# Spreading the inverse sums of the last two units by transposes, and reordering the end of attention

**Profile.** How to read it: one execution, slowest core, us unless ns; L and a number is a source line. 1 busy time by engine, 2 the same in 40 slices (tenths; PEclk the granted TensorE clock), 3 DMA queues, 4 the chain that set the end, 5 groups by cost and what they waited for, 6 DMA issues and landing times.

```text
span 135.8 us, 3210 instructions; the slowest of 8 cores (133.0 to 135.8 us)
## 1 busy us (share of the span) xinstructions
PE 127.2 (94%) x1095; PEld 119.3 (88%) x1095; DVE 101.7 (75%) x285; ACT 114.1 (84%) x250; POOL 99.4 (73%) x74
## 2 busy tenths in 40 slices
PE   7599689999979999999999999999999999999990
PEld 5288468777769999999999999999999999999980
DVE  0476999997536898899767469888786786966782
ACT  4345999995559999989999699999999999999550
POOL 3335399996306999997998598999988899898100
PEclk9999999999999999999999999999999999999998
DMA  5639940044300677776439986666686677200001
GB/s 71 173 55 277 316 171 5 4 127 121 103 0 5 168 179 214 183 187 215 120 99 187 251 310 223 157 207 211 198 252 150 206 186 186 81 0 0 5 0 39
DMA packets 8800, 19.14 MB, mean 141 GB/s; under 512 B 1224, under 2 KB 3024, under 8 KB 8784
## 3 DMA queue, kind: packets, MB, share of 16 engines
q1 hardware_dynamic: 8784, 18.94, 50.2%
HBM read 18.80 MB, written 0.14 MB: 139 GB/s over the span
## 4 chain that ended last, share of the span: by engine, by line
PE 86%; DVE 5%; DMA 3%; ACT 2%; POOL 1%; issue 1%; SPq 0%; DVEq 0%
PE bank L905 16%; PE bank L908 15%; PE bank L906 15%; PE bank L932 7%; PE bank L925 7%; PE bank L926 7%; PE bank L786 5%; PE bank L802 3%; PE bank L724 3%; PE bank L774 3%; DMA w<-in_wts 3%; DVE bank L525 2%; DVE qkpack L470 1%; POOL qhead L202 1%; PE bank L751 1%
## 5 line engine op out<-in xcount | busy, mean ns | idle before, releaser
L290 POOL TENSOR_TENSOR wlo<-wraw,whi 128x768 fp32r<-128x768 f32 (+1 forms) x44 | 80.7, 1838 | 13.2 <-ACT whi L425 11.8
L674 DVE SCALAR_TENSOR_TENSOR bank<-bank,wbias,gact 128x256 f32<-128x256 f32 x84 | 37.3, 488 | 20.5 <-ACT gact L403 20.5
L905 PE MATMUL bank<-xhi,whi 128*128 128x256 f32 x172 | 49.1, 285 | 0.4 <-ACT xhi L368 0.4
L906 PE MATMUL bank<-xhi,wlo 128*128 128x256 f32 x172 | 48.4, 281 | 0.0
L908 PE MATMUL bank<-xlo,whi 128*128 128x256 f32 x172 | 48.4, 281 | 0.0
L403 ACT ACTIVATE gact<-bank,wbias 128x256 f32<-128x256 f32 x88 | 37.3, 485 | 4.2 <-PE bank L908 3.0
L425 ACT ACTIVATE whi<-wraw 128x768 fp32r<-128x768 f32 (+1 forms) x41 | 35.3, 860 | 1.3 <-DMA wraw<-in_wpair 1.2
L905 PEld LDWEIGHTS bank<-xhi,whi 128*128 128x128 f32 x172 | 32.5, 189 | 0.7 <-ACT xhi L368 0.6
L906 PEld LDWEIGHTS bank<-xhi,wlo 128*128 128x128 f32 x172 | 32.4, 188 | 0.0
L908 PEld LDWEIGHTS bank<-xlo,whi 128*128 128x128 f32 x172 | 32.4, 188 | 0.0
L691 DVE TENSOR_TENSOR hlo<-bank,hhi 128x512 fp32r<-128x512 f32 x40 | 27.3, 683 | 0.2
(11 more groups left out here) (122 smaller groups left out, 140.4 us busy)
## 6 DMA issues: line engine op xcount, KB each, us to landing
wraw<-in_wpair SPq DMA_DIRECT2D x40, 384.0 KB, 4.0
wraw<-in_wlast SPq DMA_DIRECT2D x4, 320.0 KB, 3.7
mixb<-shares SPq DMA_DIRECT2D x1, 512.0 KB, 6.1
mask_sb<-in_mask SPq DMA_DIRECT2D x2, 128.0 KB, 3.8
x<-in_x SPq DMA_DIRECT2D x1, 128.0 KB, 2.3
w<-in_wts SPq DMA_DIRECT2D x1, 128.0 KB, 3.7
ctx_sb<-in_ctxT SPq DMA_DIRECT2D x1, 128.0 KB, 3.5
w<-in_wts SPq DMA_DIRECT2D x2, 64.0 KB, 5.6
```

The costliest lines, as they stand in the source:

```text
L290: pool.tensor_tensor(lo[:, 0:w], raw[:, 0:w], hi[:, 0:w].bitcast(F32), ALU.subtract).then_inc(s_w, 1)
L674: ins = dve.scalar_tensor_tensor(out=dst, in0=src, scalar=bias, in1=gate, op0=ALU.add, op1=ALU.mult)
L905: pe.matmul(dst, hi, xhi[:, :], start=True, stop=False)
L906: pe.matmul(dst, lo, xhi[:, :], start=False, stop=False)
```

**Timings so far.**

| | before |
|---|---|
| median of 3 runs | 137.57 us (136.87 to 137.97) |
| the profiled execution's own time | 137.57 us |
| its span on the slowest core | 135.8 us (cores 133.0 to 135.8) |
| TensorE busy | 127.2 us (94%) |
| VectorE busy | 101.7 us (75%) |
| ScalarE busy | 114.1 us (84%) |
| GpSimd busy | 99.4 us (73%) |
| chain that ended last, by engine | TensorE 86%, VectorE 5%, DMA 3%, ScalarE 2%, GpSimd 1% |

**Computes.**

```python
def attention(query, ctx, mask):                    # B=8, S=256, D=128, H=16, DK=8
    q, k, v = proj(query, wq, bq), proj(ctx, wk, bk), proj(ctx, wv, bv)
    scores = where(mask == 0, -inf, einsum('bhqd,bhkd->bhqk', q, k) / sqrt(DK))
    o = einsum('bhqk,bhkd->bhqd', softmax(scores, -1), v)
    return einsum('bsd,ed->bse', heads_to_channels(o), wo) + bo

def ffn(x):                                         # E=4, H=2730, top 2
    weights = softmax of the two largest of x @ router_w, zero elsewhere
    hidden = silu(x @ gate_w + gate_b) * (x @ up_w + up_b)
    return einsum('betc,bte->btc', hidden @ down_w + down_b, weights)

x = x + attention(layernorm(x), ctx, mask)
x = x + ffn(layernorm(x))
```

**Change tried.**

- VectorE's reciprocal of a unit's 4 sums now writes each of them 32 times, 128 elements a row instead of 4.
- The inverse sums of a unit are spread by one 128x128 transpose in place of four products of a broadcast column with the identity.
- TensorE's order: both spreads come before the weighings of units 6 and 7, which are adjacent; both transposes of the head outputs come after them.
- The copy of the first transposed head outputs goes from VectorE to ScalarE.
- Of the products in the second output bank, that of the 64-row head outputs comes last.

```diff
--- before.py
+++ after.py
@@ -84,7 +84,7 @@
         qkpack = sb("qkpack", [P, G, 2, S], F32R)
         qhead = sb("qhead", [P, G, HG, S], F32R)
         vaug = sb("vaug", [P, QT, HEADS, VW])
-        probsum, rsum = sb("probsum", [P, DIRECT, HG]), sb("rsum", [P, DIRECT, HG])
+        probsum, rsum = sb("probsum", [P, DIRECT, HG]), sb("rsum", [P, DIRECT, HG, VW])
         turn = sb("turn", [P, UNITS])
         negtop = [sb(f"negtop{r}", [P, HG]) for r in range(4)]
         prob = [sb(f"prob{r}", [P, HG, S]) for r in range(2)]
@@ -386,6 +386,8 @@
             half1(UNITS - 1)
             act.wait_ge(s_spread_r, DIRECT)
             act.activation(inverse[:, :, :], inverse_bank[:, 0:DIRECT * P], ACT.Copy).then_inc(s_inv, 1)
+            act.wait_ge(s_ot, 1)
+            act.activation(oT[:, 0:P], oT_bank[0][:, 0:P], ACT.Copy).then_inc(s_oT0, 1)
             act.wait_ge(s_ot, 2)
             rows = DK * HG * (G - DIRECT)
             act.activation(oT[0:rows, P:2 * P], oT_bank[1][0:rows, 0:P], ACT.Copy).then_inc(s_oT1, 1)
@@ -557,7 +559,7 @@
 
             def invert_sums(d):
                 dve.wait_ge(s_exp, 2 * (UNITS - DIRECT + d + 1))
-                dve.reciprocal(rsum[:, d, :], probsum[:, d, :]).then_inc(s_rsum, 1)
+                dve.reciprocal(rsum[:, d, :, :], probsum[:, d, :].unsqueeze(2).to_broadcast([P, HG, VW])).then_inc(s_rsum, 1)
 
             def new_x(t):
                 return wo_bank[t][:, 0:P]
@@ -584,8 +586,6 @@
             invert_sums(1)
             for qt in range(QT):
                 divide(qt)
-            dve.wait_ge(s_ot, 1)
-            dve.tensor_copy(oT[:, 0:P], oT_bank[0][:, 0:P]).then_inc(s_oT0, 1)
             for d in range(DIRECT):
                 divide_direct(d)
 
@@ -807,10 +807,8 @@
 
                 pe.wait_ge(s_rsum, d + 1)
                 pe.wait_ge(s_exp, 2 * UNITS)
-                for j in range(HG):
-                    ins = pe.matmul(inverse_bank[32 * j:32 * j + VW, d * P:(d + 1) * P],
-                                    rsum[:, d, j:j + 1].to_broadcast([P, VW]), ident, start=True, stop=True)
-                ins.then_inc(s_spread_r, 1)
+                pe.transpose(inverse_bank[:, d * P:(d + 1) * P], rsum[:, d, :, :].rearrange("p j r -> p (j r)"),
+                             ident).then_inc(s_spread_r, 1)
 
             def transpose_ov(qt):
                 pe.wait_ge(s_ov, qt + 1)
@@ -834,11 +832,11 @@
                 rows = P if qt == 0 else DK * HG * (G - DIRECT)
                 pe.wait_ge((s_oT0, s_oT1)[qt], 1)
                 return pe.matmul(wo_bank[qt][:, 0:P], oT[0:rows, qt * P:(qt + 1) * P], w4[0:rows, 3, :],
-                                 start=False, stop=qt == 0)
+                                 start=False, stop=True)
 
             def project_direct(d):
                 pe.wait_ge(s_od, d + 1)
-                return pe.matmul(wo_bank[1][:, 0:P], odiv[:, d, :], wo_sb[:, d, :], start=False, stop=d == DIRECT - 1)
+                return pe.matmul(wo_bank[1][:, 0:P], odiv[:, d, :], wo_sb[:, d, :], start=False, stop=False)
 
             def transpose_xn2(qt):
                 pe.wait_ge(s_xn2, qt + 1)
@@ -869,19 +867,19 @@
             transpose_ov(0)
             transpose_probs(UNITS - 1, 1)
             transpose_ov(1)
-            weigh_values(UNITS - 2)
             spread_inverses(0)
             spread_inverses(1)
+            weigh_values(UNITS - 2)
+            weigh_values(UNITS - 1)
             transpose_o(0)
-            weigh_values(UNITS - 1)
             transpose_o(1)
             pe.wait_ge(s_wo_in, 32)
             add_residual(0)
             project_out(0).then_inc(s_wo, 1)
             add_residual(1)
             project_direct(0)
-            project_out(1)
-            project_direct(1).then_inc(s_wo, 1)
+            project_direct(1)
+            project_out(1).then_inc(s_wo, 1)
             keep_warm(TAIL_WARM, inverse_bank)
             for qt in range(QT):
                 transpose_xn2(qt)
```

**Predicted.** The prediction took one serial chain, TensorE without a gap through attention, then layer norm and feed-forward, as the bound. -0.22 - 0.2 + 0.1 made about -0.3 us with short inversions: 137.3 us, range 136.6 to 137.9.

**Outcome.** Run time went up by 0.66%.

| | before | changed |
|---|---|---|
| median | 137.69 us (136.87 to 138.81, 10 runs) | 138.63 us (138.05 to 139.61, 10 runs) |
| ratio to before, 95% interval | 1 | 1.0066 [1.0038, 1.0095] |
| profiled execution's own time | 137.57 us | 138.61 us |
| its span on the slowest core | 135.8 us | 136.7 us |

The changed kernel is slower by 0.94 us between the medians, 0.66% by the ratio.

The account below looks back on a forecast made before the run.

Parts of the forecast that it names:

- the sizing of the longer inversions: VectorE's inversions, grown from 4 to 128 elements a row: 0.3 us at 1 ns an element, 0.65 us at 4 ns.
- the bad case: Inversions at 4 ns an element: TensorE stands 0.4 us or more before the weighings; sum near zero or +0.2 us.
- Two transposes for eight products, -0.22 us: Spreading the inverse sums: eight fp32 matmuls, sixteen passes in 0.44 us, become two transposes of 0.22 us.
- The 64-row product moved to the end, -0.2 us: Last output products: with one change fewer back from the 64-row shape, about 0.2 us goes.
- Both transposes late and both copies on ScalarE, +0.1 us: Behind the last weighing: first 0.27 us copy hides only behind second transpose and residual's product; about 0.1 us comes back.
- The sum without long inversions, -0.3 us: End of attention with short inversions: -0.22 - 0.2 + 0.1, about -0.3 us.
- The strongest way to end slower: Two 0.65 us inversions delay the last probabilities' copy and both weighings, the last product gains nothing: 137.9 us.
- That the saving or the loss reaches the end: From attention's end through second layer norm and feed-forward, one serial chain: what this stretch saves should reach the end.

**Why the prediction was wrong.**

The prediction was 137.3 us in a range of 136.6 to 137.9, unchanged within 1%, most likely faster by 0.3 us. Its baseline was the median of the first three executions, 137.57 us. The kernel took 138.63 us beside 137.69 over ten executions each: within 1%, but slower, and outside the range.

Below, "the stretch" is the end of attention, from VectorE's copy of the weighed values of units 4 and 5 to the first product of the feed-forward part: 7.98 us before, 8.84 us in the changed kernel.

**The main cause.** VectorE's reciprocal of 128 elements a row takes 0.94 us, twice, where 0.17 us stood. In VectorE's order first reciprocal, copy of the last unit's probabilities and second reciprocal stand behind one another, and in the trace they follow without a gap, from 30.99 to 33.34 us. TensorE stands still for 1.02 us before it can spread the second inverse sums. The change also put the spreads ahead of both weighings in TensorE's own order, so 1.0 us of weighings, which needed no inverse sums, stood behind that wait. Shown by: the long reciprocals alone, in the otherwise unchanged kernel, made it slower by 0.49% and its stretch 8.60 us long; with 32 elements in place of 128 and nothing else different in this stretch, the changed kernel became 0.37% faster than the kernel before (interval 0.04 to 0.7%), with a stretch of 7.66 us. So the long reciprocals cost the changed kernel 8.84 - 7.66 = 1.18 us of the stretch, and what the rest of the change gained, 0.32 us, hid a part of that. Most of the 1.18 us is the 1.02 us of waiting ahead of the second spread.

**The step that failed** is the sizing of the longer inversions. The prediction put the low price at 1 ns an element (0.3 us for 128) and took it for its forecast, and the high one at 4 ns (0.65 us); four sizes measured give 6.2 ns, and 0.94 us for 128. It had seen the mechanism, TensorE standing ahead of the weighings, but counted that wait as next to nothing in its forecast and as 0.4 us or more in the bad case; it is 1.02 us. The rows at hand spoke against 1 ns: four elements took 0.17 us and sixteen 0.23 us, which is 0.06 / 12 = 5 ns an element, and 0.17 + 124 x 5 ns would have been 0.79 us. The prediction noted that the sixteen came from another memory and went by 1 and 4 ns, for which it gave no source. The Trainium skill, VectorE: DVE Perf Modes, section First, the fixed hardware budget, says that the reciprocal is an iterative divide with a repeat count of 8. Read as eight clock cycles an element, at the 0.96 GHz that the same page's section Specifications gives, that is an estimated 8.3 ns; the trace agrees that an element is dear, but with 6.2 ns it is lower, and the measurement decides.

**Two transposes for eight products, -0.22 us: nearly right.** With 32 elements, where the waits are gone, two transposes took 0.28 us in the chain where the eight products took 0.44 before, so 0.16 us went.

**The 64-row product moved to the end, -0.2 us: right.** Before, the last direct pair, behind the 64-row pair, took 0.43 us; after, both direct pairs together took 0.45 us where they had taken 0.22 + 0.43, and the 64-row pair took 0.43 where it had taken 0.42.

**Both transposes late and both copies on ScalarE, +0.1 us: the sum came out near by luck, from two sizes that it missed.** The product that waits for the first copy took 0.49 us where it had taken 0.22, behind a gap of 0.03, so 0.30 us came back and not 0.1. But weighings and transposes, each now next to its like, took 1.01 + 0.37 us where before they took 0.57 + 0.26 + 0.57 + 0.23, 0.25 us less. In sum +0.05 us. From the chain of the kernel before:

```profile
32.15 0.57 PE bank L802 x16
...
33.16 0.26 PE bank L824
33.41 0.57 PE bank L802 x16
33.99 0.23 PE bank L824
```

**The sum without long inversions, -0.3 us: right, partly by that luck.** With 32 elements, where TensorE does not wait for a reciprocal, the stretch was 0.32 us shorter (-0.16 - 0.20 + 0.05 makes -0.31).

**The strongest way to end slower** was the right one, and too mild: 137.9 us for two reciprocals of 0.65 us, against 138.63 us for two of 0.94.

**That the saving or the loss reaches the end: right.** The stretch grew by 0.86 us and the time by 0.94, and the feed-forward part behind it took 95.1 us either way.

**What to carry to other kernels.**

Spreading a result by computing it more often is free only where an element is cheap: here 32 copies of 4 inverses cost 0.77 us more in each of two reciprocals, to save 0.16 us of products. Price the new instruction from two sizes in the trace, as slope and start, even where the sizes come from another memory. And when an engine's order is changed, put the work that depends on nothing new ahead of the work that waits; here 1.0 us of weighings could have run under the reciprocal, and with the spreads behind them the stretch fell from 8.84 to 8.01 us. The long instruction still held back what stood behind it in its own engine's order: with short reciprocals the stretch was 7.66 us.

**What the runs showed of the hardware.**

- The reciprocal of VectorE: 168, 342, 540 and 939 ns for 4, 32, 64 and 128 elements a row, fp32 in SBUF, so 6.2 ns for each further element. The duration was 0.94 us for the first as for the second, though a GpSimd subtraction ran through all but 0.14 us of the first and through 0.55 us of the second.
- A copy of 128 elements a row from SBUF to SBUF took 0.23 us with no GpSimd instruction beside it and 1.80 us when it began 0.09 us behind a GpSimd subtraction of 1.81 us.
- A pair of passes of 128x128 behind a pair with 64 rows took 0.43 us, behind another of full height 0.22 us, and the pair with 64 rows 0.42 to 0.43 us itself. What makes the difference was not tried apart.
